# Last stage of a two-layer graph network: the edge scatter adds gated sums to stored rows, in place of writing whole rows

**Trace summary.** One profiled execution on the slowest core, in us unless ns is written; L12 is line 12 of the kernel. 1 busy time (PEld: TensorE's weight loads), 2 busy tenths in 40 slices (PEclk: granted clock), 3 DMA queues, 4 the chain that ended last, 5 costly groups with the idle time before them and its releaser, 6 DMA issues. The chain is left out here.

```text
span 3548.1 us, 54112 instructions
## 1 busy us (share of the span) xinstructions
PE 2925.2 (82%) x13746; PEld 1452.8 (41%) x13746; DVE 3071.6 (87%) x4798; ACT 1850.2 (52%) x3876; POOL 2259.5 (64%) x1964
## 2 busy tenths in 40 slices
PE   5778999999999999699999999466666468888887
PEld 0003444444444444334444444244444234444444
DVE  8998999999999999656656565799998779999997
ACT  5665655655656656334455555233332356666665
POOL 6777787777787777767400000688888776655555
PEclk9999999999999999899999999788888789999998
DMA  7783222232222222164433333466666444444442
GB/s 231 246 248 99 76 79 78 75 79 78 75 79 78 75 75 69 47 189 132 120 113 108 112 109 107 148 199 200 200 200 192 136 128 139 139 139 139 139 139 81
DMA packets 365772, 451.81 MB, mean 127 GB/s; under 512 B 98903, under 2 KB 200518, under 8 KB 365622
## 3 DMA queue, kind: packets, MB, share of 16 engines
q10 hardware_dynamic: 178946, 258.12, 23.2%
q1 hardware_dynamic: 123956, 133.04, 12.1%
q0 software_dynamic: 62720, 58.88, 7.9%
HBM read 287.27 MB, written 167.99 MB: 128 GB/s over the span
## 5 line engine op out<-in xcount | busy, mean ns | idle before, releaser
L407 POOL DMA_INDIRECT Gr<-in_x,gidx x784 | 905.9, 1156 | 253.3 <-issue 224.9
L1248 POOL DMA_INDIRECT Gr<-y_rows,gidx x392 | 495.3, 1263 | 620.6 <-DMA gidx<-in_src_groups 501.4
L1259 POOL DMA_INDIRECT out_rows<-Oe,sidx x392 | 429.4, 1095 | 260.2 <-ACT Oe L1323 165.2
L941 ACT ACTIVATE R<-ps,b1c 128x512 f32<-128x512 f32 x294 | 202.9, 690 | 345.6 <-PE ps L1052 329.5
L417 POOL DMA_INDIRECT z_rows<-Os,oidx x224 | 264.8, 1182 | 75.2 <-issue 67.4
L1052 PE MATMUL ps<-XT,w 64*128 64x512 f32 x1176 | 293.5, 617 | 0.0
L990 DVE TENSOR_SCALAR R<-ps,b1c 128x512 f32<-128x512 f32 x294 | 220.5, 750 | 80.7 <-PE ps L1052 75.5
L555 ACT ACTIVATE HT<-ps 128x512 f32<-128x512 f32 x98 | 58.5, 597 | 436.7 <-PE ps L473 434.7
L1041 PE MATMUL ps<-R,w 128*64 128x512 f32 x1176 | 284.8, 605 | 1.2 <-ACT R L941 0.7
L463 PE MATMUL ps<-B,sel 128*128 128x512 f32 x392 | 195.0, 620 | 105.4 <-DVE B L738 105.3
L650 DVE TENSOR_TENSOR_SCAN GM<-ps,GM,PR 128x512 f32<-128x512 f32 x194 | 245.4, 1265 | 0.0
(11 more groups left out here) (200 smaller groups left out, 7430.2 us busy)
## 6 DMA issues: line engine op xcount, KB each, us to landing
X_nodes<-in_x ACTq DMA_DIRECT2D x196, 256.0 KB, 3.0
X_edges<-x_ends ACTq DMA_DIRECT2D x196, 256.0 KB, 2.7
z_rows<-hn ACTq DMA_DIRECT2D x98, 256.0 KB, 2.1
x_ends<-Gr SPq DMA_DIRECT2D x98, 256.0 KB, 2.1
Zt<-z_rows SPq DMA_DIRECT2D x98, 256.0 KB
y_rows<-Y SPq DMA_DIRECT2D x98, 256.0 KB, 2.1
Y_nodes<-y_rows ACTq DMA_DIRECT2D x98, 256.0 KB, 3.2
out_rows<-On ACTq DMA_DIRECT2D x98, 256.0 KB, 2.0
```

Of the source, the lines that this page charges most:

```text
L407: eng.indirect_dma_start(out=Gr[:, t.slot(), 2 * g + side, :], out_offset=None, in_=a["x"], in_offset=bass.IndirectOffsetOnAxis(ap=gidx[:, ...
L941: eng.activation(R[:, t.slot(1, 2), 0, k], pH[2 * k][:, :], ACT.Relu, bias=b1c[:, k:k + 1]).then_inc(relu_a, 1)
L1248: eng.indirect_dma_start(out=Gr[:, i % RING, g, :], out_offset=None, in_=y_rows, in_offset=bass.IndirectOffsetOnAxis(ap=gidx[:, EU - 1 - i ...
L1259: eng.indirect_dma_start(out=out, out_offset=bass.IndirectOffsetOnAxis(ap=sidx[:, i, g:g + 1], axis=0), in_=Oe[:, i % RING, g, :], in_offs ...
```

**Timings so far.**

| what | value |
|---|---|
| time, median of 3 | 3551.49 us |
| profiled execution, its time and its span | 3549.84 us, 3548.1 us |
| busy share of the span | PE 82%, DVE 87%, ACT 52%, POOL 64% |
| mean granted TensorE clock | 0.938 |
| scatters of the last stage (L1259) | 392, 429.4 us busy |
| gathers of the last stage (L1248) | 392, 495.3 us busy |

**Computes.**

```python
h = relu(layernorm(x))                       # 100000 nodes, 64 features
x = x + L0(h, src, dst)                      # GATv2 layer, batch norms, feed-forward
h = relu(layernorm(x))
proj = h @ W_kernel + W_bias
hh, Q, K, V = split(proj, 4, axis=-1)
edges = Q[dst] + K[src] + (edge_attr @ We_kernel + We_bias)      # 50000 edges, sorted by dst
eta = sigmoid(edges)
x = x + hh + segment_sum(eta * V[src], dst)  # the last stage
```

**Modification.** The edge part no longer carries the rows of x. ScalarE's products of the x rows with the mask of run ends go, `W` holds one half, the transposes and `HD` have 64 rows in place of 128, the matmuls of `HD` with `wo` go, and with them the bias row in `AG` and `wag`. The sums alone go through `Oe`, and each scatter has an add as its compute operation, onto the rows that the node part stored. The slots of `xf` are free once the rows are centred. In VectorE's start two small writes become bare semaphore increments.

```diff
@@ plus_shift
-                await_free(eng, on_ready if b is n_ else x2_ready, t, 2)
+                await_free(eng, on_ready if b is n_ else e_.xc_ready, t, 2)
@@ GpSimd, scatter
                             in_=Oe[:, i % RING, g, :], in_offset=None, bounds_check=last_row,
-                            oob_is_err=False).then_inc(scattered[i % RING], 16)
+                            oob_is_err=False, compute_op=ALU.add).then_inc(scattered[i % RING], 16)
@@ ScalarE, edges
-                    if t.has(4, EU):
-                        s, s2 = t.slot(4), t.slot(4, 2)
-                        u = EU - 1 - t.unit(4)
-                        await_unit(eng, e_.xf_ready, t, 4)
-                        await_free(eng, edge_turned, t, 4, 2)
-                        for g in range(GROUPS):
-                            mm = eng.activation(W[:, s2, GROUPS + g, 1], e_.xf[:, s, GROUPS + g], ACT.Copy,
-                                                scale=live[:, u, 1, g:g + 1])
-                        mm.then_inc(x2_ready, 1)
@@ VectorE, start
-                eng.memset(AG[D:D + 1, :, :], 1.0).then_inc(w_zeroed, 1)
+                eng.sem_inc(w_zeroed, 1)
-                eng.tensor_copy(wo[D:P, :], ident[D:P, D:P]).then_inc(live_ready, 1)
+                eng.sem_inc(live_ready, 1)
@@ VectorE, edges
-                        eng.tensor_tensor_scan(HD[:, s], sm[:, s], pD[:, :],
+                        eng.tensor_tensor_scan(HD[:, s], sm[0:D, s], pD[0:D, :],
-                            out=W[:, s2, :, 0], in0=e_.xc[:, s], scalar=0.0,
+                            out=W[:, s2], in0=e_.xc[:, s], scalar=0.0,
@@ TensorE, edges
                         for g in range(GROUPS):
-                            eng.matmul(o[:, g * D:g * D + D], HD[:, t.slot(7), g * P:g * P + P], wo[:, :],
-                                       start=True, stop=False)
                             mm = eng.matmul(o[:, g * D:g * D + D], AG[:, t.slot(7), g * P:g * P + P], wag[:, :],
-                                            start=False, stop=True)
+                                            start=True, stop=True)
...
-                        await_unit(eng, x2_ready, t, 4)
...
-                            eng.transpose(pS[0:D, to:to + P], W[:, s2, g, 0], flip[:, :])
-                            mm = eng.transpose(pD[:, to:to + P],
-                                               W[:, s2, GROUPS + g].rearrange("p k d -> p (k d)"), flip[:, :])
+                            eng.transpose(pS[0:D, to:to + P], W[:, s2, g], flip[:, :])
+                            mm = eng.transpose(pD[0:D, to:to + P], W[:, s2, GROUPS + g], flip[:, :])
```

More of the change, by code:

```diff
@@ L1102, in build @@
             wke = sb(c, "wke", [P, D])
-            wq = sb(c, "wq", [P, D])
+            wq = sb(c, "wq", [D, D])
             wv = sb(c, "wv", [P, D])
-            wo = sb(c, "wo", [P, D])
             wag = sb(c, "wag", [P, D])
@@ L1115, in build @@
             rm = sb(c, "rm", [P, RING, ROWS])
-            W = sb(c, "W_s4", [P, 2, ROWS, 2, D])
+            W = sb(c, "W_s4", [P, 2, ROWS, D])
             HS = sb(c, "HS", [P, RING, UNIT])
-            HD = sb(c, "HD", [P, RING, UNIT])
+            HD = sb(c, "HD", [D, RING, UNIT])
             sm = sb(c, "sm", [P, RING, UNIT])
@@ L1148, in build @@
             rm_ready = sem(c, "rm_ready")
-            x2_ready = sem(c, "x2_ready")
             edge_turned = sem(c, "edge_turned")
@@ L1164, in build @@
             ZEROED = 7
-            LOADS = 9 + ROWS + 4
+            LOADS = 7 + ROWS + 4
             links4 = [0]
@@ L1274, in _ @@
                                  (wq[0:D, :], Wk[:, D:2 * D]), (wv[0:D, :], Wk[:, 3 * D:4 * D]),
-                                 (wo[0:D, :], Wk[:, 0:D]), (wag[0:D, :], a["ident"][0:D, 0:D]),
-                                 (wag[D:D + 1, :], wb[:, 0:D])):
+                                 (wag[0:D, :], a["ident"][0:D, 0:D])):
                     eng.dma_start(dst, src).then_inc(w_loaded, 16)
```

**Outcome.** The kernel now needs 2.9% more time.

The changed kernel takes 3656.88 us (median of 4 runs, 3653.89 to 3658.49) against 3551.84 us before (4 runs): a ratio of 1.0292, with a 95% interval of 1.028 to 1.0305. It is 2.9% slower, outside the range of 3538 to 3600 us. The profiled execution has a span of 3653.4 us.

The account below looks back on a forecast made before the run. The prediction took VectorE to bound the edge stage, with the scatter's add hidden in GpSimd's idle time. It summed 3551.5 less 4 (lighter engines) plus 1 (tail) to about 3548 us, range 3538 to 3600.

Parts of the forecast that it names:

- VectorE sets the pace before the change: Edge stage, 3000 to 3400 us: VectorE is busy for 198.30 and 197.45 of each 200 us, about 7.4 us a unit.
- the work taken from ScalarE and TensorE is off the path: Edge stage: ScalarE row products (1.34 us a unit), eight TensorE passes and half the transposes go, nearly all from idle-time engines.
- That lightening wins 4 us: Edge stage: VectorE wins back idle time as its waits on lighter engines shrink, at most 7 us, counted as 4.
- GpSimd becomes the limit once an accumulating scatter holds it for over about 1.45 us: Edge stage's 392 scatters: 1.755 us available each, 0.305 of it issue; the limit is a third above the present hold.
- An accumulating scatter is likely only a little longer than a plain one: Edge stage's scatters: the add was taken to bring a small rise over 1.088 us of GpSimd, with no row showing one.
- that slack: GpSimd's spare time per edge-stage scatter: 1.755 us available against 1.39 us used, issue included.
- The strongest way to lose: Edge-stage scatters: descriptor writing half as long again, 1.63 + 0.305 us times 392 is 759 us, output buffers back up, 3622 us.
- 0.36 had been put on slower: Whole kernel: chance 0.36 of slower, beside 0.22 for faster by over 0.2% and 0.42 for within 0.2%.
- One microsecond at the tail for the last add to land: Kernel's end, after the last scatter: about 1 us added for its add to land.

**Why the prediction was wrong.**

The main cause: an indirect scatter with an add holds GpSimd for 1544 ns (median; 1717 ns in the mean) where a plain one holds it for 974 (1095), and with 0.305 us of issue the 392 scatters of the edge stage take 793 us, one after the other, where before, at VectorE's pace, they started over 688. The limit of the stage moved from VectorE to GpSimd. With the add taken off and all else of the change kept, the kernel took 3545.78 us against 3656.88 with it; with the add put on the kernel before and nothing else, it took 3664.52 us (one run).

- *VectorE sets the pace before the change, and the work taken from ScalarE and TensorE is off the path.* Right. Without the add, VectorE is busy for 200.00 and 199.86 of 200 us where it had 198.30 and 197.45. Its wait for the transposes ahead of the scan that holds the receiver's row becomes shorter: from 3040 us on it sums to 3.5 us in place of 5.3.
- *That lightening wins 4 us.* Right, as far as the runs can tell. In the profiled executions without the add and before, the scatters start over 684.5 us in place of 688.3, 3.8 us less. By the medians the gain is 7.4 us (3553.16 to 3545.78), but the runs of the kernel before spread from 3548.88 to 3563.0 us, so anything from 3 to 7 us fits.
- *GpSimd becomes the limit once an accumulating scatter holds it for over about 1.45 us.* Right for the kernel's end. Taken from the first scatter's start at 2850.6 us to the last one's at 3538.9, 688 us for 392 makes 1.755 us each with issue. That is a mean over the whole row of scatters and not VectorE's pace: the same trace has 108 scatters in 200 us, 1.85 us each, and the mean is lower because the sums of the first four units (16 scatters) are ready before the first scatter starts. With 64 rows in each accumulating scatter in place of 128 the hold was 1.517 us in the mean, 1.822 with issue. VectorE was then as busy as without the add (198.95 and 200.00 of 200 us) and finished only 1.8 us later than before the change, yet the kernel took 3574.83 us (one run), as GpSimd never worked off those 16: 19 scatters were still to start when VectorE was done, where it had been 7.
- *An accumulating scatter is likely only a little longer than a plain one, and hides in that slack.* Wrong; this is the step that failed. It is 0.62 us longer in the mean, well over the slack of 1.755 - 1.39 = 0.36 us. No row of the profile had an accumulating scatter, so "small" had nothing under it. With the right size, the same sum gives the result: 392 x (1.717 + 0.305) = 793 us, 105 us more than 688, and the spans differ by 105.3 us (2.6 of these are a later first scatter, so the match to a few tenths is chance).
- *The strongest way to lose: half as long again, 3622 us.* This was the case that came, and larger: 1.717 us in place of 1.63, and 3656.88 us. The range ended at 3600 us, below the time worked out for it, though 0.36 had been put on slower; a range has to reach a rival with such a chance.
- *One microsecond at the tail for the last add to land.* Not seen: from the end of the last scatter to the end of the span it is 7.7 us with the add and 8.2 us without.

That the hold is GpSimd's own and does not wait for the DMA engines' reads, adds and writes was tried by sending practically all rows out of bounds, with the add still in the instruction: the scatter queue's share of the DMA engines fell from 23.6% to 3.8%, the scatter stayed at 1542 ns shortest and 1544 median, and the kernel took 3647.9 us (one run). This agrees with the Trainium skill, the page "Perfetto Trace Analysis", section "DMA Instruction — SWDGE (GPSIMD)", which has the profiler's end of such an instruction at the last descriptor made, not at the data moved.

From there the delay goes back through the four buffers of `Oe`. GpSimd, with no idle time but issue, frees a buffer too late; ScalarE, which before had waited for a scatter once, waits for one in 89 of 98 units, 236.3 us in all; what follows that copy in ScalarE's program comes late, and VectorE, which waits for it, falls from 198 to 182 us of 200.

What in the instruction takes the 0.57 us (1544 - 974) is not shown. With 64 rows in place of 128 an accumulating scatter shortens by 136 ns only. If all rows cost alike, 128 of them make 272 ns of the 1544, by this estimate, and the rest goes with the instruction. A plain scatter with 64 rows was not run, so how much of the 0.57 us goes with the rows is open.

**What to carry to other kernels.**

An engine with idle time has a price limit for each instruction: the time between its first and last one, divided by their number. Work that out for the engine that receives new work. If no row prices the new form of an instruction, "small" is a guess, and the range has to reach well past the price at which the limit moves: here that was a third more, the case weighed as a loss was half as much again (3622 us), and the measured hold was 58% more (1.717 against 1.088 us). In this kernel the add in the scatter spared the reading and carrying of the old rows on engines that had time to spare, and put a cost on each of 392 instructions of GpSimd, which had less to spare than that.

**What the runs showed that was not expected.**

- A scatter with an add makes more packets. The whole program's counts for the scatter and gather queue, before and after (packets, MB, share of 16 engines):

```profile
q0 software_dynamic: 62720, 58.88, 7.9%
```

```profile
q0 software_dynamic: 106624, 58.92, 12.8%
```

  The difference of 43,904 is 112 for each of the 392 scatters. The count is the same 106,624 with practically every row out of bounds, and with 64 rows a scatter it is 81,536, which is 25,088 or 392 x 64 less: one packet a row, and a row out of bounds still has one. The bytes are the same and the DMA engines have room: their share rose from 0.46 to 0.61 in the stage.
- The Trainium skill, page "DMA: Bandwidth & Descriptors", section "Anatomy of one DMA — SWDGE (gpsimd) path", calls the making of descriptors small and variable beside the landing of the data. In this stage the hold that the profile shows is not small in sum: 1.717 us for each of 392 scatters is 673.3 us, and it sets the kernel's end; how much of it is the making of descriptors the profile does not separate.
- Scatters are longer while the other engines work than when they are done. In the kernel after, the last 20 scatters, after VectorE's last instruction, take 1.54 to 1.56 us each, while the mean over the stage is 1717 ns. This lengthening adds (1717 - 1544) x 392 = 68 us, and before it was (1095 - 974) x 392 = 47 us, hidden in the slack. It was there with practically no bytes moved (mean 1705 ns), so the data of the adds don't make it. The traces show what it goes with: VectorE's elementwise instructions that take both their tensors from SBUF, the on-chip memory (those that write `v_edges`, `xf_edges`, `xc_edges`, `rm` and `W_s`). The scans and the product with `GT` take one of theirs from `ps`, in the memory of the matmul results, and the reductions take one alone. In the kernel before, 101 scatters have such an instruction under way 0.2 us after their start, and 99 of these are over 0.1 us longer than the shortest, against 13 of the other 291. These 99 end 0.83 to 0.89 us after that instruction does. In the kernel after it is 119 of 168 against 39 of 224. No run took such an instruction away, so that it is the cause is not shown.
